# Transformer layer on eight cores: the order of loads and of matmul groups in the first stage

**Trace summary.** How to read it: one execution, slowest core, us unless ns; L and a number is a source line. 1 busy time by engine, 2 the same in 40 slices (tenths; PEclk the granted TensorE clock), 3 DMA queues, 4 the chain that set the end, 5 groups by cost and what they waited for, 6 DMA issues and landing times.

```text
span 1392.7 us, 31067 instructions; the slowest of 8 cores (1383.0 to 1392.7 us)
## 1 busy us (share of the span) xinstructions
PE 1315.5 (94%) x10297; PEld 784.8 (56%) x10456; DVE 874.2 (63%) x1646; ACT 650.9 (47%) x1101; POOL 176.3 (13%) x348
## 2 busy tenths in 40 slices
PE   3898999999999999999999999949999999999996
PEld 2674766766766756756757757525444444444443
DVE  4778456555655656655655634316777777777787
ACT  4665656656556556556556556723212121222122
POOL 1112212112112212212112112210000000000000
PEclk8999999999999999999999999979999999999999
DMA  8850266456445446414315204369343445334322
GB/s 276 268 135 24 44 107 97 90 100 97 93 87 100 97 79 107 104 46 105 76 49 105 62 13 88 114 208 265 77 135 91 107 126 131 96 102 145 98 60 93
DMA packets 138098, 149.54 MB, mean 107 GB/s; under 512 B 105172, under 2 KB 114520, under 8 KB 129496
## 3 DMA queue, kind: packets, MB, share of 16 engines
q1 hardware_dynamic: 128728, 101.92, 26.9%
q0 software_dynamic: 9216, 45.62, 17.7%
HBM read 133.88 MB, written 37.75 MB: 123 GB/s over the span
## 4 chain that ended last, share of the span: by engine, by line
PE 83%; DMA 5%; DVE 5%; issue 3%; DVEq 2%; ACT 1%; POOL 0%; SPq 0%; ACTq 0%; POOLq 0%
PE fb L394 23%; PE fb L384 12%; PE sc L537 10%; PE zb L464 8%; PE zb L525 7%; PE fb L525 7%; PE sc L444 6%; PE zb L537 3%; DMA r<-x 2%; DMA zs<-ws 1%; PE fb L334 1%; DMA r<-fwt 1%; PE fb L327 1%; PE sc L345 1%; PE sc L525 1%
## 5 line engine op out<-in xcount | busy, mean ns | idle before, releaser
L936 ACT ACTIVATE ws<-sc,mneg 128x512 bf16<-128x512 f32 (+3 forms) x640 | 395.2, 623 | 331.3 <-PE sc L444 307.9
L394 PE MATMUL fb<-r,ws 128*128 128x512 bf16 x1623 | 417.1, 379 | 6.5 <-DVE ws L626 1.9
L394 PEld LDWEIGHTS fb<-r,ws 128*128 128x128 bf16 x1680 | 161.1, 98 | 150.3 <-issue 13.8
L464 PE MATMUL zb<-ws 128*128 128x129 bf16 x2176 | 228.9, 221 | 3.7 <-POOL ws L1070 2.8
L464 PEld LDWEIGHTS zb<-ws 128*128 128x128 bf16 x2176 | 165.4, 98 | 96.4 <-issue 8.1
L384 PE MATMUL fb<-ws,r 128*128 128x128 bf16 x3136 | 207.2, 219 | 5.5 <-issue 3.8
L1070 POOL TENSOR_TENSOR ws<-ws,tri_sb 128x128 bf16<-128x128 bf16 x256 | 125.6, 496 | 618.4 <-ACT ws L936 616.3
L384 PEld LDWEIGHTS fb<-ws,r 128*128 128x128 bf16 x3136 | 190.9, 98 | 20.6
L444 PE MATMUL sc<-ws 128*128 128x512 bf16 (+3 forms) x575 | 198.1, 346 | 2.2 <-ACT ws L936 2.1
L878 ACT ACTIVATE rstd<-mv,small_sb 128x1 f32<-128x1 f32 x64 | 18.9, 295 | 305.8 <-DVE mv L839 114.8
L537 PE MATMUL sc<-r 128*128 128x512 fp8e4 x720 | 160.3, 379 | 0.0
(11 more groups left out here) (112 smaller groups left out, 1210.7 us busy)
## 6 DMA issues: line engine op xcount, KB each, us to landing
r<-x SPq DMA_DIRECT2D x24, 1024.0 KB, 7.5
r<-fwt SPq DMA_DIRECT2D x64, 256.0 KB, 6.0
out<-ws SPq DMA_DIRECT2D x15, 1024.0 KB, 5.0
zs<-ws SPq DMA_DIRECT2D x64, 128.0 KB, 4.1
wob<-wo POOLq DMA_DIRECT2D x16, 512.0 KB, 13.1
r<-wob POOLq DMA_DIRECT2D x4, 2048.0 KB, 18.7
ws<-x SPq DMA_DIRECT2D x8, 1024.0 KB, 7.4
ws<-wq POOLq DMA_DIRECT2D x15, 512.0 KB, 7.5
```

The source lines that it names most:

```text
L394: ins = e.matmul(bank[:], w[:, a * 1024 + c * 128:a * 1024 + (c + 1) * 128], b[:, c, t * 512:(t + 1) * 512], start=(first and c == 0), sto ...
L464: ins = e.matmul(zb[u % 3][:, (r % 2) * VW:(r % 2) * VW + 129], P[n % NPT][:, r * 128:(r + 1) * 128], V2[(h // 2) % 2][:, j, h % 2, 0:129] ...
L936: e.activation(P[n % NPT][:, c0:512], bank_s[n][:, c0:512], AF.Exp, bias=mneg[h % 2][:, 0:1], scale=C_ATTN).then_inc(t_exp, 1)
```

**Timings so far.**

| | us |
|---|---|
| time before, median of 3 | 1393.69 (1392.5 to 1393.74) |
| the profiled execution's own time | 1394.29 |
| its span, slowest core (4) | 1392.7 |
| spans of the eight cores | 1383.0 to 1392.7 |
| TensorE (PE) matmul, busy | 1315.5 (94%) |
| VectorE (DVE), busy | 874.2 (63%) |
| ScalarE (ACT), busy | 650.9 (47%) |
| GpSimd (POOL), busy | 176.3 (13%) |

**Computes.**

```python
# x: [8, 2048, 2048]; 16 heads of 128
h = layernorm(x)
q, k, v = h @ W_Q + b_Q, h @ W_K + b_K, h @ W_V + b_V
attn = softmax(causal(q @ k.T / sqrt(128)))
x = x + layernorm((attn @ v) @ W_O + b_O)
alpha = mean(abs(W), axis=1)
bw = where(W >= 0, 1, -1) * alpha
x = x + layernorm(layernorm(x) @ bw.T + bias)
```

**Patch.** x tile 0 is loaded in four column quarters, each with its own semaphore, and its statistics are taken quarter by quarter. Tile 1 is issued before the two halves of the V weights. The K weights are issued behind tile 3 and the Q weights behind tile 4 (before: behind tiles 5 and 6), and their casts on GpSimd are placed after tiles 3 and 4 accordingly. The small constants and the first V bias are issued behind tile 5 instead of tile 3. `order_a` runs T 1 before V 0, K 0 before T 4, and Q 0 before T 6. VectorE and ScalarE handle tiles 0 to 4 one by one, and look one tile ahead from tile 5 on (before: from tile 2 on).

```diff
--- before.py
+++ after.py
@@ -221,6 +221,7 @@
 
     sem = nc.alloc_semaphore
     s_const, s_eye, s_x = sem("const"), sem("eye"), [sem(f"x{i}") for i in range(4)]
+    s_x0 = [sem(f"x0_{i}") for i in range(4)]
     s_small, s_warm = sem("small"), sem("warm")
     a_apc, a_nmr = sem("a_apc"), sem("a_nmr")
     s_wst, a_cast = [sem(f"wst{i}") for i in range(4)], sem("a_cast")
@@ -258,9 +259,9 @@
         return 16 * h + j + 1
 
 
-    order_a = [("T", 0), ("V", 0), ("T", 1), ("V", 1), ("T", 2), ("T", 3), ("V", 2), ("T", 4), ("V", 3), ("K", 0),
-               ("T", 5), ("V", 4), ("V", 5), ("T", 6), ("Q", 0), ("T", 7), ("V", 6), ("V", 7), ("T", 8), ("K", 1),
-               ("T", 9), ("V", 8), ("T", 10), ("V", 9), ("Q", 1), ("T", 11), ("V", 10), ("T", 12), ("V", 11), ("K", 2),
+    order_a = [("T", 0), ("T", 1), ("V", 0), ("T", 2), ("V", 1), ("T", 3), ("V", 2), ("K", 0), ("T", 4), ("V", 3),
+               ("T", 5), ("V", 4), ("Q", 0), ("T", 6), ("V", 5), ("T", 7), ("V", 6), ("K", 1), ("T", 8), ("V", 7),
+               ("Q", 1), ("T", 9), ("V", 8), ("T", 10), ("V", 9), ("T", 11), ("V", 10), ("K", 2), ("T", 12), ("V", 11),
                ("T", 13), ("V", 12), ("T", 14), ("Q", 2), ("T", 15), ("V", 13), ("V", 14), ("K", 3), ("V", 15), ("Q", 3),
                ("NK", 0), ("W", 0), ("NQ", 0), ("W", 1)]
     stage_a = [key for key in order_a if key[0] != "T"]
@@ -725,7 +726,14 @@
             if t >= 3:
                 e.wait_ge(a_rstd, t - 2)
                 e.wait_ge(a_nmr, t - 2)
-            e.wait_ge(s_x[t % 4], 16 * (t // 4 + 1))
+            if t == 0:
+                for g in range(4):
+                    e.wait_ge(s_x0[g], 16)
+                    e.bn_stats(st6[0][:, 6 * g:6 * g + 6], xa[0][:, 512 * g:512 * (g + 1)])
+                e.drain()
+                e.bn_aggr(mv2[0][:], st6[0][:]).then_inc(a_aggr, 1)
+                return
+            e.wait_ge(s_x[t % 4], 16 * ((t + 3) // 4))
             stats(xa[t % 4], t % 3).then_inc(a_aggr, 1)
 
         def apply_a(t):
@@ -736,16 +744,17 @@
             e.tensor_scalar(ln1bf[t % 4][:, 0:1024], xa[t % 4][:, 0:1024], mv2[t % 3][:, 0:1], rstd[t % 3][:, 0:1],
                             ALU.subtract, ALU.mult).then_inc(a_app, 1)
 
-        stats_a(0)
-        apply_a(0)
-        stats_a(1)
-        apply_a(1)
-        for t in range(2, NT + 1):
+        for t in range(5):
+            stats_a(t)
+            apply_a(t)
+            if t >= 3:
+                v_evac(t - 3, bank_a[("V", t - 3)])
+        for t in range(5, NT + 1):
             if t < NT:
                 stats_a(t)
-            if t >= 3:
+            if t >= 6:
                 apply_a(t - 1)
-                v_evac(t - 3, bank_a[("V", t - 3)])
+            v_evac(t - 3, bank_a[("V", t - 3)])
         combine_t(0, 0)
         combine_t(0, 1)
         v_evac(14, bank_a[("V", 14)])
@@ -956,7 +965,7 @@
         ready, late = 0, []
         for kind, u in order_a:
             if kind == "T":
-                while ready < min(NT, u + (1 if u < 2 else 2)):
+                while ready < min(NT, u + (1 if u < 5 else 2)):
                     rstd_a(ready)
                     apply_right(ready)
                     ready += 1
@@ -1054,7 +1063,7 @@
             if t == 15:
                 e.dma_start(wb[1][:, 0:4096], wv_h.ap()[1]).then_inc(s_wv, 16)
             shift(t)
-            for p in {0: range(4), 4: (4, 5), 5: (6, 7)}.get(t, ()):
+            for p in {1: range(4), 3: (4, 5), 4: (6, 7)}.get(t, ()):
                 cast(p)
         e.wait_ge(s_const, 16 * 4)
         for h in range(H):
@@ -1124,7 +1133,8 @@
             e.dma_start(al_h.ap()[i * 512:(i + 1) * 512].rearrange("(a n) -> a n", a=1),
                         alst[0:1, :]).then_inc(s_al, 16)
 
-        e.dma_start(xa[0], x_h.ap()[0:128, :]).then_inc(s_x[0], 16)
+        for g in range(4):
+            e.dma_start(xa[0][:, 512 * g:512 * (g + 1)], x_h.ap()[0:128, 512 * g:512 * (g + 1)]).then_inc(s_x0[g], 16)
         e.dma_start(small[:], small_h.ap()).then_inc(s_small, 16)
         e.dma_start(eye[:], eye_h.ap()).then_inc(s_eye, 16)
         def load_weight(p):
@@ -1133,21 +1143,22 @@
                 e.wait_ge(a_cast, 2 * (p - 1))
             e.dma_start(wst[p % 2], src).then_inc(s_wst[p], 16)
 
-        load_weight(0)
-        load_weight(1)
         for t in range(1, NT):
             if t >= 4:
                 e.wait_ge(a_app, t - 3)
                 e.wait_ge(a_apc, t - 3)
             e.dma_start(xa[t % 4], x_h.ap()[t * 128:(t + 1) * 128, :]).then_inc(s_x[t % 4], 16)
+            if t == 1:
+                load_weight(0)
+                load_weight(1)
             if t == 3:
+                load_weight(2)
+            if t == 4:
+                load_weight(3)
+            if t == 5:
                 for dst, src in ((bqk, bqk_h), (tri, tri_h), (onem, onem_h), (meanw, mean_h)):
                     e.dma_start(dst[:], src.ap()).then_inc(s_const, 16)
                 load_bv(0)
-            if t == 5:
-                load_weight(2)
-            if t == 6:
-                load_weight(3)
             if t == 7:
                 load_bv(1)
         load_fw(0)
```

**Estimate beforehand.** Landing order of x tiles and weights bounds until about 50 us, full TensorE from 51.80; net 0.2 us plus 0 to 1.2 us for constants makes about 0.5 us on 1393.69: 1394.2 us, range 1390.8 to 1397.0.

**After the run.** Run time went up by 0.77%.

The changed kernel took 1404.18 us (median of 4 runs) against 1393.47 us before: ratio 1.0077, 95% interval 1.0057 to 1.0097. That is slower by 0.77%, about 10.7 us. The prediction was 1394.2 us with a range up to 1397.0; the time lies outside it.

What follows compares the result with a forecast made beforehand.

Steps and rivals of the forecast that it cites:

- from 51.80 us TensorE is full, and the stage ends when its remaining groups are done: First stage: TensorE has no idle time from 51.80 us (9.95 of 10 us busy at 60 to 70), so remaining groups decide.
- tile 6 lands about 3 us later, net 0.2 us: Ahead of TensorE filling up: both weight transfers precede tile 6, landing near 45.3 us; TensorE fills at 49.1, net 0.2 later.
- the sum of 0.5 us: Both delays together, tile 6's net 0.2 us and the constants' 0 to 1.2 us: about 0.5 us later of 1393.69.
- The second term: At K 0 before tile 4, ScalarE waits for small constants landing at 40 to 41.5 us, adding 0 to 1.2 us.
- the first loads: Tile 0 in quarters, tile 1 ahead of V weights: first transposes earlier, but TensorE idles there anyway; no size given.
- its two tails: Constants and tile 6 landing a few us earlier than the spacing says gives 1389.5 us; constants after 44 us gives 1397.
- late landing: Small constants, queued behind tile 5, land after 44 us: 1397 us.

**Why the prediction was wrong.**

**The step that failed first: "from 51.80 us TensorE is full, and the stage ends when its remaining groups are done".** That was true of the order before, and I carried it over to an order that it was not true of. In the changed kernel TensorE waits four times from tile 7's transposes on, 2.06 + 1.91 + 1.51 + 1.91 = 7.4 us on the slowest core and 7.4 to 7.8 us on every core. The main cause of the loss is the new order of the groups from there on: T 11 and T 14 have only one transpose and one V group between them and the V group whose evacuation VectorE does first, and K 2 stands directly behind the one V group that follows its last transpose. These three waits are 5.3 us. With the old order from T 7 on put back alone, the kernel went from 0.77% to 0.38% above before (1401.73 us against 1397.08 us of before on that chip); with the new order from there on put alone into the kernel before, it was 0.43% slower (1403.15 us). So this part is 5.4 to 6 of the 10.7 us. The prediction named some of the durations that would have shown it, and never compared them: from the end of one V group, VectorE needs about 4.6 us to evacuate it, take the statistics of the next tile and normalize the tile that TensorE wants, and a transpose group and a V group give TensorE only 2.8 us of work. From T 8 on the old order always had a K or Q group of 3.4 us in that place as well.

**The wait of 2.06 us ahead of K 1 has another cause, for the most part.** With the new order from T 7 on alone in the kernel before, it was only 0.4 to 0.5 us on every core. With the old order from T 7 on in the changed kernel, 2.1 us stood ahead of V 7 instead, and were the only wait left on six of eight cores. With the whole old order and all other parts of the change kept, it was gone; the kernel was then 0.22% above before, not 0.38% (1398.9 us against 1396.42 us), a step that is smaller than the two intervals. The trace names the early Q 0: while TensorE does Q 0, ScalarE has nothing (2.55 us idle until T 6), and must then copy T 6, evacuate Q 0 and normalize half of tile 8 before it copies T 7. Q 0 was not moved by itself, so that it is Q 0 and no other part of the early order is argued from the trace.

**The term "tile 6 lands about 3 us later, net 0.2 us", and with it the sum of 0.5 us for all that lies ahead of T 7, was mis-sized.** From the slowest core before to the slowest core after, T 7 begins only 1.0 us later (59.48 and 60.48 us), near the sum. In the mean of the eight cores it begins 4.0 us later (55.7 and 59.7 us), of the 11.3 us by which the stage ends later. The time of tile 6 itself was foreseen well: 45 to 46.5 us, and 46.39 us on the slowest core, 45.4 in the mean. What was off is what it was set against: tile 6 was first used at 42.49 us on the slowest core, but at 39.5 us in the mean. The other cores had more to lose: the end of the stage moved by 5.7 us on the core that was slowest before, and by 10.2 to 14.6 us on the seven others. A change that acts on every core is read from their mean, or at least from a second core.

The tile that lost most is one to which the prediction gave no time, tile 5, which both weights now precede: its statistics start at 42.3 us, not 33.95, and then 5, 6 and 7 follow on VectorE with no wait for a transfer. Moving only the two weight issues in the kernel before cost 0.43% (0.28 to 0.59; 1400.47 us against 1396.42 us). That is more than the 0.22% (0.07 to 0.37) of the kernel with all of the new loads and the old order; the intervals overlap, and the stage ended at 106.3 us in the mean of the cores in both. So the early weights can account for all that is left without the order. Whether the quarters of tile 0, tile 1 ahead of the V weights, the casts of the V weights behind tile 1, or handling tiles 0 to 4 one by one gives or takes something was not tried alone.

**The second term, ScalarE's wait for the small constants, was right as a mechanism and wrong as a cost.** K 0 ahead of tile 4 makes ScalarE wait for them. The wait came, 3.2 to 4.4 us on the eight cores, until 41.3 us on the slowest, where 40 to 41.5 was foreseen. The Trainium skill, DMA: Bandwidth & Descriptors, section "Queues, rings and completion order", says that each of the DMA engines consumes its descriptors in ring order; by that rule small transfers issued behind a large one stand in line, and the trace agrees (the K and Q biases, issued at 25.03 us, landed 13.0 us later). But issuing them behind tile 2 left the time where it was (0.72% above before, against 0.77%), for tile 5 itself landed no sooner: its statistics started at 43.2 us in the mean of the cores, and at 43.1 us in a kernel of the same chip that had the constants late. Two waits ended close together, and taking one away showed only the other.

**What was right, and what was not, of the first loads.** That they bring nothing to the end fits the runs, as no kernel that kept them was faster than before. But not all of the first transposes came earlier. Those of tile 1 did, from 22.8 to 18.5 us in the mean of the cores. Those of tile 0 began 0.8 us later (11.9 and 12.8 us), for with the tile in quarters its statistics were complete later, though their first instruction began earlier (7.4 and 5.8 us): the instruction that sums them up starts at 9.9 us before and at 10.8 us in the changed kernel, and in each of the four other kernels with the quarters at 11.0 to 11.4 us.

**The range failed with the sum.** Of its two tails, only late landing was priced upward (1397). That a new static order may have waits of its own was not on the list at all.

**What to carry to other kernels.**

When the diff reorders work on an engine that is full, walk the new order against each neighbour's program: for every group, sum the engine's work between the group that releases the neighbour and the group that needs its result, and compare it with the neighbour's chain (here 2.8 us of work against about 4.6 us of chain). A full engine in the old profile says only that the old order passed this test. And a transfer moved forward moves others back: look at the first consumer that it now precedes, on a typical core and not only on the slowest.

**What the runs showed of the hardware.**

The waits ahead of T 11, K 2 and T 14 are 1.91, 1.51 and 1.91 us on the slowest core of the changed kernel and again in the kernel with the new order alone, in another set of runs. On the eight cores of the changed kernel they are 1.9, 1.5 to 1.7 and 1.9 us, although tile 7's statistics start anywhere between 48.06 and 50.98 us. Here, once the engines were in step with each other, the arrival of data no longer showed. The Trainium skill, Trainium Architecture — The Big Picture, section "Inside one NeuronCore", describes each engine as having its own instruction stream, joined only by semaphores; the trace agrees, in that VectorE idled 1.91 us ahead of V 8's evacuation and then began the next tile's statistics with no wait for its transfer.
